# Two attention layers on one core: shared products in another order of slots, a shorter product loop in the setup, and another order of the last element's work

**Profiler page.** How to read it: one execution, slowest core, us unless ns; L and a number is a source line. 1 busy time by engine, 2 the same in 40 slices (tenths; PEclk the granted TensorE clock), 3 DMA queues, 4 the chain that set the end, 5 groups by cost and what they waited for, 6 DMA issues and landing times. The chain is left out here.

```text
span 2047.4 us, 50084 instructions
## 1 busy us (share of the span) xinstructions
PE 1883.8 (92%) x16538; PEld 1525.3 (74%) x16538; DVE 1397.5 (68%) x4193; ACT 1067.3 (52%) x2005; POOL 544.4 (27%) x802
## 2 busy tenths in 40 slices
PE   7989998999999998999769999998799999999994
PEld 6876776666667676766559999997588888888883
DVE  5647787777778787877456666665576776767662
ACT  3535665665656565665433333332465756566652
POOL 0033222222222222222211111121224343434332
PEclk9998999999999999999879999999799999999997
DMA  8945444444444444444132111101202010111101
GB/s 215 244 122 99 85 97 94 93 92 87 95 88 97 89 93 89 94 83 95 34 134 81 53 41 41 41 31 46 79 26 69 35 66 34 49 50 33 57 25 44
DMA packets 72046, 159.81 MB, mean 78 GB/s; under 512 B 17870, under 2 KB 25511, under 8 KB 71079
## 3 DMA queue, kind: packets, MB, share of 16 engines
q1 hardware_dynamic: 69798, 156.82, 31.9%
q10 hardware_dynamic: 2048, 0.53, 0.1%
HBM read 79.10 MB, written 27.33 MB: 52 GB/s over the span
## 5 line engine op out<-in xcount | busy, mean ns | idle before, releaser
L595 DVE CUSTOM_DVE_ANT_0 soft_nat<-soft_nat,soft_neg_mask 128x512 f32<-128x512 f32 (+3 forms) x1024 | 479.7, 515 | 154.0 <-PE soft_nat L668 149.4
L522 ACT ACTIVATE soft_pT<-soft_st 128x512 f32<-128x512 f32 x640 | 375.2, 598 | 339.5 <-PE soft_st L683 337.5
L500 POOL TENSOR_SCALAR_AFFINE_SELECT soft_pT<-soft_pT 128x256 f32<-128x256 f32 (+1 forms) x384 | 177.0, 482 | 618.2 <-ACT soft_pT L522 578.3
L683 PE MATMUL soft_st<-soft_pack 97*128 97x512 f32 (+3 forms) x1024 | 294.9, 350 | 26.4 <-DMA soft_pack<-soft_mrow 24.4
L668 PE MATMUL soft_nat<-soft_pack 96*128 96x512 f32 (+3 forms) x1024 | 285.3, 340 | 21.4 <-issue 17.3
L668 PEld LDWEIGHTS soft_nat<-soft_pack 96*128 96x128 f32 x1024 | 177.6, 195 | 65.9 <-issue 41.1
L683 PEld LDWEIGHTS soft_st<-soft_pack 97*128 97x128 f32 x1024 | 168.3, 193 | 52.6 <-DMA soft_pack<-soft_mrow 43.5
L1698 ACT ACTIVATE ffn_g<-ffn_up 128x512 f32<-128x512 f32 x128 | 76.5, 597 | 219.3 <-PE ffn_up L1760 218.4
L699 PE MATMUL soft_pv<-soft_pT,soft_vaug 128*32 128x512 f32 (+3 forms) x2048 | 169.9, 451 | 1.5 <-ACT soft_oT L537 1.5
L1775 PE MATMUL ffn_down<-ffn_w_hi,ffn_g_lo 128*128 128x256 f32 x512 | 145.0, 283 | 0.0
L1775 PE MATMUL ffn_down<-ffn_w_lo,ffn_g_hi 128*128 128x256 f32 x512 | 144.9, 283 | 0.0
(11 more groups left out here) (245 smaller groups left out, 4268.3 us busy)
## 6 DMA issues: line engine op xcount, KB each, us to landing
soft_pack<-soft_split SPq DMA_DIRECT2D x768, 64.0 KB, 2.4
set_raw<-in_ab SPq DMA_DIRECT2D x64, 320.0 KB, 15.1
soft_ln_x<-in_x SPq DMA_DIRECT2D x16, 512.0 KB, 3.6
soft_late<-in_x SPq DMA_DIRECT2D x16, 512.0 KB, 3.8
x_after<-soft_late SPq DMA_DIRECT2D x16, 512.0 KB, 2.9
ffn_x<-x_after SPq DMA_DIRECT2D x16, 512.0 KB, 4.0
x_after<-ffn_x SPq DMA_DIRECT2D x16, 512.0 KB, 2.9
lin_ln_x<-x_after SPq DMA_DIRECT2D x16, 512.0 KB, 4.0
```

Of the source, the lines that this page charges most:

```text
L500: e.affine_select(out=part, in_=part, pattern=[[0, part.shape[1]], [1, P]], compare_op=ALU.is_ge, fill=0.0, base=0, channel_multiplier=-1) ...
L522: e.activation(dst, bank[:], ACT.Exp, scale=float(HD) ** -0.5).then_inc(s[f"exp{i}_done"], 1)
L595: mm = e.tensor_tensor_reduce(bank[:, at:at + keys], bank[:, at:at + keys], neg_mask[:, S - keys:S], 1.0, LOWEST, ALU.add, ALU.max, cols[: ...
L683: mm = e.matmul(bank[:, at:at + S - P * t], pack[0:rows, 1, hd, P * t:P * t + P], pack[0:rows, 0, hd, P * t:S], start=True, stop=True, ski ...
```

**Timings so far.**

- time, median of 3 runs: 2049.96 us (2045.93 to 2056.82)
- the profiled execution's own time: 2049.12 us
- its span: 2047.4 us
- TensorE busy: 1883.8 us, 92%
- VectorE busy: 1397.5 us, 68%
- ScalarE busy: 1067.3 us, 52%
- GpSimd busy: 544.4 us, 27%
- TensorE busy, 260 to 560 us (softmax layer): 279.67 of 300 us, granted clock 0.98
- TensorE busy, 560 to 1060 us (softmax layer, then the step to the feed-forward part): 443.40 of 500 us, granted clock 0.95
- TensorE busy, 1500 to 1960 us (tail): 454.21 of 460 us, granted clock 1.00
- TensorE busy, 1960 us to the end: 59.30 of 87.40 us, granted clock 0.84

**Reference program.**

```python
# per layer; sa, ca, ga, sb, cb, gb are 256 wide per element, from silu(c) @ wmod
h = layernorm(x) * (1 + ca) + sa
x = x + ga * attention(h)          # layer 0: causal softmax, layer 1: linear attention
h = layernorm(x) * (1 + cb) + sb
x = x + gb * ffn(h)                # layer 0: gelu(h @ W1) @ W2, layer 1: h @ (W + lora).T + b
# layer 0: W1 and W2 are composed of the 32 of 64 pairs with the largest logits
W = einsum('k,kir,kro->io', softmax(top32), A[top32], B[top32])
```

**Modification.** Three edits. In the softmax phase the table SHARED has other slots and another order: the second query product (qk 2) goes from slot 29 to 24, ahead of both transposes of the normalised output (aT 0 from 25 to 28, aT 1 from 27 to 29), nrm 1 from 5 to 4, nrm 2 from 15 to 14, and o 0 from 31 to 33. In the setup 24 of the 32 products are written out, where it was 20, and the loop has two passes, where it had three; the first element's transposes stay behind the twentieth product. In the tail the second last body has its own plan: o 1 moves to another bank, and the other element's second transpose (hT2 1) moves behind it; the last element's sums are added on GpSimd ahead of the other element's outputs, its statistics come at slots 18 and 20 and its variance at 20. In the last body hT2 1 takes another bank.

```diff
@@ -331,11 +331,10 @@
 
 
 
-    SHARED = [("hT", 0, 1, 0), ("mt", 7, -1, 2), ("hT", 1, 1, 3), ("nrm", 1, -1, 5), ("mt", 0, 0, 7), ("qk", 0, 1, 8),
-              ("qk", 1, 1, 10), ("mt", 1, 0, 12), ("nrm", 2, -1, 15), ("mt", 2, 0, 17), ("v", 0, 1, 18), ("v", 1, 1, 20),
-              ("mt", 3, 0, 22), ("nrm", 3, -1, 23), ("aT", 0, -1, 25), ("mt", 4, 0, 27), ("aT", 1, -1, 27),
-              ("qk", 2, 1, 29), ("o", 0, -1, 31), ("mt", 5, 0, 32), ("nrm", 0, 0, 34), ("qk", 3, 1, 36), ("mt", 6, 0, 37),
-              ("o", 1, -1, 38)]
+    SHARED = [("hT", 0, 1, 0), ("mt", 7, -1, 2), ("hT", 1, 1, 3), ("nrm", 1, -1, 4), ("mt", 0, 0, 7), ("qk", 0, 1, 8),
+              ("qk", 1, 1, 10), ("mt", 1, 0, 12), ("nrm", 2, -1, 14), ("mt", 2, 0, 17), ("v", 0, 1, 18), ("v", 1, 1, 20),
+              ("mt", 3, 0, 22), ("nrm", 3, -1, 23), ("qk", 2, 1, 24), ("mt", 4, 0, 27), ("aT", 0, -1, 28), ("aT", 1, -1, 29),
+              ("mt", 5, 0, 32), ("o", 0, -1, 33), ("nrm", 0, 0, 34), ("qk", 3, 1, 36), ("mt", 6, 0, 37), ("o", 1, -1, 38)]
 
     READ = {"nrm": (s["on_done"], 4), "hT": (norm.s["h32_done"], C),
             "qk": (s["qk_lo_done"], 4), "v": (s["v_done"], 2),
@@ -856,8 +855,23 @@
             (17, "out", 0, -2, 0), (18, "kv", 1, 0, 1), (19, "out", 1, -2, 2), (20, "values", 2, 0, None), (22, "qk", 0, 1, 0),
             (23, "scores", 3, 0, None), (24, "nrm", 2, 0, 1), (25, "qk", 1, 1, 2), (28, "v", 0, 1, 0),
             (27, "values", 3, 0, None), (28, "v", 1, 1, 1), (29, "kn", 0, 1, 2)]
+    def moved(plan, entry, to):
+        rest = [x for x in plan if x[1:4] != entry[1:4]]
+        at = next((i for i, x in enumerate(rest) if x[1:4] == to), 0)
+        return rest[:at + 1] + [entry] + rest[at + 1:]
+
+    PLAN_DRAIN = moved(moved(PLAN, (14, "o", 1, -1, 1), ("hT", 1, 1)), (15, "hT2", 1, -2, 2), ("o", 1, -1))
+    PLAN_END = [(at, what, part, off, 1 if (what, part) == ("hT2", 1) else bank) for at, what, part, off, bank in PLAN]
+
+    def plan_of(b):
+
+        return (PLAN_DRAIN if b == n else PLAN_END if b == n + 1 else PLAN) if isinstance(b, int) else PLAN
+
     STATISTICS = (10, 11, 12, 13)
-    STATISTICS2 = (22, 22, 25, 25)
+
+    def statistics2_of(b):
+
+        return ((18, 18, 20, 20), 20) if isinstance(b, int) and b == n else ((22, 22, 25, 25), 26)
 
     ACT_STEPS = {"scores": (("copy", 1),), "values": (("oT", 2),), "hT": (("hT", 1),), "hT2": (("hT2", 1),),
                  "v": (("v", 2),), "aT": (("aT", 1),), "kn": (("kn", 1),), "qk": (("ex", 1), ("km", 4))}
@@ -880,15 +894,15 @@
                 at, body = at + len(PLAN), body - 1
             if isinstance(body, int) and body < -1:
                 return
-            _, what, part, off, bank = PLAN[at]
-            if bank == PLAN[j][4] and valid(body + off, n):
+            _, what, part, off, bank = plan_of(body)[at]
+            if bank == plan_of(b)[j][4] and valid(body + off, n):
                 e.wait_ge(*read(what, part, body + off))
                 return
             at -= 1
 
     def due(steps, b, slot_):
 
-        for at, what, part, off, bank in PLAN:
+        for at, what, part, off, bank in plan_of(b):
             for step, later in steps.get(what, ()):
                 bb = b + off - (at + later) // SLOTS
                 if (at + later) % SLOTS == slot_ and valid(bb, n):
@@ -967,7 +981,13 @@
                 for slot_ in range(SLOTS):
                     if slot_ == 15 and valid(b + 2, n):
                         norm.rsqrt(e, b + 2)
-                    if slot_ == 27 and valid(b - 1, n):
+                    last = isinstance(b, int) and b == n
+                    if slot_ == 20 and last:
+                        e.wait_ge(s["xres_loaded"], 16 * b)
+                        add(b - 1, 0)
+                        add(b - 1, 1)
+                        norm2.rsqrt(e, b - 1)
+                    if slot_ == 27 and valid(b - 1, n) and not last:
                         norm2.rsqrt(e, b - 1)
                     for step, g, bb, _ in due(POOL_STEPS, b, slot_):
                         for i in range(2):
@@ -978,7 +998,7 @@
                                             base=0, channel_multiplier=-1).then_inc(s["masked"], 1)
                     if slot_ in (20, 22) and valid(b - 2, n):
                         add2(b - 2, (slot_ - 20) // 2)
-                    if slot_ in (21, 23) and valid(b - 1, n):
+                    if slot_ in (21, 23) and valid(b - 1, n) and not last:
                         i = (slot_ - 21) // 2
                         if i == 0:
                             e.wait_ge(s["xres_loaded"], 16 * b)
@@ -1096,11 +1116,12 @@
                         if slot_ == 14:
                             norm.variance(e, b + 2)
                     if valid(b - 1, n):
+                        slots, last = statistics2_of(b)
                         for t in range(T):
-                            if slot_ == STATISTICS2[t]:
+                            if slot_ == slots[t]:
                                 e.wait_ge(s["x_done"], 2 * (b - 1) + t // 2 + 1)
                                 norm2.statistics(e, b - 1, t)
-                        if slot_ == 26:
+                        if slot_ == last:
                             norm2.variance(e, b - 1)
                     for step, part, bb, bank in due(DVE_STEPS, b, slot_):
                         if step == "copy":
@@ -1324,7 +1345,7 @@
                     mm.then_inc(s["w_ready"], 1)
 
             def body(b):
-                for j, (at, what, part, off, bank) in enumerate(PLAN):
+                for j, (at, what, part, off, bank) in enumerate(plan_of(b)):
                     if not valid(b + off, n) or (what == "hT" and isinstance(b, int) and b == -1):
                         continue
                     if bank is not None:
@@ -1602,15 +1623,16 @@
                                           skip_group_check=True)
                 mm.then_inc(s["multiplied"], 1)
 
-            STATIC = PAIRS + RING
+            STATIC = PAIRS + 2 * RING
 
             for slot in range(STATIC):
                 if slot in (0, 8):
                     modulation(slot // 8)
                 multiply(slot, slot % RING, slot // PAIRS)
-            e.wait_ge(s["summed"], 4)
-            for c in range(C):
-                norm.transpose(e, 0, c, acc[0][c])
+                if slot == PAIRS + RING - 1:
+                    e.wait_ge(s["summed"], 4)
+                    for c in range(C):
+                        norm.transpose(e, 0, c, acc[0][c])
             with e.Fori(0, (SLOTS - STATIC) // RING) as i:
                 for r in range(RING):
                     multiply(i * RING + (STATIC + r), r, 1)
```

**Predicted.** The prediction took TensorE to bound the kernel in the softmax layer, where the change acts most. It summed 14 us there and 6 us at the end to 20 us, from 2050 to 2030 us, range 2017 to 2045.

**Effect.** The changed kernel took 1998.88 us (median of 4 runs, 1994.31 to 1999.43); the kernel before, run beside it, 2052.88 us. The kernel before scatters more than the changed one: beside the experiments its runs lie between 2027.58 and 2058.91 us. Why is open.

What follows compares the result with a forecast made beforehand.

Steps and rivals of the forecast that it cites:

- The second query product hides the 13.1 us: Softmax layer: six matmuls placed before the transposes of the normalised output fill their 13.1 us idle time on TensorE.
- Of the 23.7 us of waiting for the row of maxima a quarter, about 6, is saved: Softmax layer: three other products moved between the transpose of the maxima and the scores save about 6 of 23.7 us.
- Of the 19 us of these two, 14 are taken: Softmax layer: some 19 us with the sixteenth element, taken as 14, since VectorE and the row's transfer set new waits.
- the setup's shorter loop wins at most 3 us, and none is counted: Setup: one pass written out; softmax jumps cost 17.3 us in six passes, so at most 3 us, none counted.
- The end wins 6 us: End of the kernel: earlier sums and the other bank together save 6 us, with nothing overlapping it.
- 4.5 was forecast: End: with the sums ahead, the last element's transposes come about 4.5 us earlier.
- The 1.59 us that the second half of these transposes waited for its bank: End: using the other bank saves the 1.59 us wait of a second transpose.
- The statistics stood behind one output multiplication: End: even with the sums ahead, the statistics still stand behind one output multiplication, which ended at 2020 us.
- The way to a longer time: Softmax layer: ScalarE waits for copies, 2 us in each of 16 elements, delaying exponentials; 2062 us; chance of slower 0.04.

**Why the prediction was wrong.**

The forecast was 2030 us, range 2017 to 2045; the kernel took 1998.9. Its direction and two of its mechanisms held, but one source of the gain was counted as nothing and another at half its size.

**The main cause: the new order of the softmax layer's slots puts other products where TensorE waited, which is worth 24 us or more; the second is that TensorE no longer waits for its own code when the layer's loop jumps back, 5 to 15 us.** In the traces 49.8 us were won, 39.5 of them in the softmax layer, where 14 were forecast, and 8.0 at the end, where 6 were. The layer's 39.5 us can be divided in two ways:

- *The order of the slots, 24 to 34 us, the largest part.* With the old order put back in the changed kernel it took 2022.7 us, 23.8 more, and the layer 24.5 us more. The other end of the range is the changed kernel with its loop's code pushed on so that waits at the jumps returned: its layer took 871.5 us where the kernel before took 905.8. These 34 us hold some 6 that are not the order's, as the returned waits were 11.2 us and not 17.3. The wait of the normalised output's transposes fell from 13.1 to 0.9 us and that for the row of the scores' maxima from 24.4 to 7.9 us over the whole span.
- *Where the loop's code lies, 5 to 15 us in the layer.* Before, each of five jumps back to the start of the softmax loop left TensorE idle for 3.3 to 3.6 us, and its code was loaded anew in every pass (34 instruction packets between 400 and 800 us; none in the changed kernel). 48 one-column products put at the start of the kernel before, with nothing else changed, took the waits away: 2029.3 us, ratio 0.9896 (0.9867 to 0.9925). The setup's part of the change alone did it too: 2036.5 us, ratio 0.9956 (0.9923 to 0.9989). 32 products put at the start of the changed kernel brought such waits back: 2009.4 us, 10.5 more. By the medians the code's place is thus worth 10 to 22 us. Counted in matmuls and weight loads ahead of the loop, 192 more than in the kernel before took the waits away, and 0, 320 and 384 left them. What decides between these places was not found.

Point by point:

- *The second query product hides the 13.1 us for which the transposes of the normalised output waited.* Right: 0.9 us were left.
- *Of the 23.7 us of waiting for the row of maxima a quarter, about 6, is saved.* This step was mis-sized: the DMA part of that wait fell from 22.5 to 6.0 us, three quarters. Each single wait was short: the kernel before waited 48 times for 24.4 us, 0.5 us each and 1.3 at most, and what was moved in between takes 0.6 us (a transposition back) to 1.6 us (a projection), so that it filled most of the gaps. The size stood in the trace of the kernel before, in the number of the waits beside their sum. With two transpositions put back to their old slots the wait rose to 19.8 us, behind exactly the two transposes of the maxima that they had followed. Three moved products were counted, but the second query product is a fourth: it too now follows a transpose of the maxima, behind which the wait fell from 5.2 to 1.2 us.
- *Of the 19 us of these two, 14 are taken, as VectorE and the row's transfer would set new waits.* This deduction of 5 us was not borne out: the order alone was worth 24 us. The new wait, 9.1 us for ScalarE, came from the jumps (8.2 of it); it is there with the old order too, 8.7 us.
- *The softmax loop's jumps cost 17.3 us; the setup's shorter loop wins at most 3 us, and none is counted.* This is the step that failed. It took the jumps' cost as fixed and read the setup edit by what it does in the setup, where indeed nothing was won (the softmax layer starts at 133.5 us where it was 133.1). What it did was to push the code of a later loop 192 instructions on, and the waits at that loop's jumps went; there were five, so 3.5 us each and not a sixth of 17.3. The reload could have been seen beforehand, in the 34 instruction packets between 400 and 800 us; that this shift would end it could not be read from that trace.
- The jump's 3.5 us were not won whole. ScalarE's own jump takes 2.3 us and was hidden behind TensorE's; now TensorE waits 1.6 to 1.8 us for ScalarE at each of the five jumps, 8.2 us where it was 17.3. The clock also stood higher: in the 9 us behind the first jump the granted clock was 0.71 before and 0.81 after, where 1.00 is 2.4 GHz and the lower level 1.2 GHz. What that gave back was not measured by itself.
- *The end wins 6 us.* Right in mechanism, 8.0 in size. From the transposition of the last attention output to the last element's first normalised transpose the time fell from 26.1 to 19.8 us, 6.4 where 4.5 was forecast: besides the earlier sums (which GpSimd now adds ahead of the other element's outputs), the output products no longer stood behind the other element's second transpose, and began 2.2 us sooner. The 1.59 us that the second half of these transposes waited for its bank are gone as forecast, and from the first transpose to the first output product behind it 1.4 us were won. The statistics stood behind one output multiplication, as forecast.
- *The way to a longer time: ScalarE waits for the copies that read the projection's destination.* It did not happen: no such wait of ScalarE stands in the changed kernel's trace.

The Trainium skill, "Runtime: NRT & Kernel Launch", section Instruction fetch mechanics, says that an engine's instructions come in blocks of 16 KiB (256 instructions), that TensorE's memory for them holds 128 KiB, and that a taken branch whose target is not in the current window of two pages waits until that page has been fetched. The traces agree with the blocks and the wait: 1.65 MB in 101 packets are 16.3 KB each, and TensorE's waits at the jump came and went with the packets. By that page of the Trainium skill 128 KiB are eight blocks; a pass of the loop is 736 matmuls and as many weight loads, so as an estimate from its figures at least 5.75 blocks, and it depends on the place how many blocks it touches. The same section of the Trainium skill says that the memory is only two lines; on TensorE the measurement decides otherwise, since the changed kernel's loop, by this estimate longer than two blocks, ran from 400 to 800 us without a packet of q8, the queue whose packets came with TensorE's waits.

**What to carry to other kernels.**

When a hardware loop's first instruction on an engine stands idle at every pass with no releaser, look at the instruction queue's packets in a window of several passes: if each pass loads its code, some instructions more ahead of the loop can settle it, and others can bring it back after a change that has nothing to do with it. Here 192 settled it, twice that number did not, and 128 in the changed kernel brought it back, so several lengths are worth a try. Then look at who is next: the other engines' jumps were hidden behind the first one's. A short wait that recurs is worth dividing by its count before it is priced: where one moved product is longer than the single wait, it can fill most of them, here three quarters.

**What the runs showed of the hardware.**

- A jump back to code that must be loaded cost TensorE between 2.2 us (11.2 us in five) and 3.5 us (17.3 in five) of idle time, in the same loop at different places of its code. Why it differs stays open.
- An f32 product with 64 columns, or with a single one, showed as two matmuls with two weight loads (16730 and 16634 matmuls where 16538 were before), so a filler that is meant to have a certain length in instructions has to be counted in the trace. 96 of the larger ones took 41.2 us at the start of the program, 0.21 us for each matmul, and delayed what came next by 33.0 us; the 48 of one column took 2.5 us within the wait there, which fell from 9.1 to 5.4 us, without delaying anything.
- At a jump at which TensorE did not wait, ScalarE stood idle for 2.3 to 2.4 us and VectorE for 2.0 to 2.1 us (five jumps in the changed kernel). Why is open.
